# Experts of the second layer written out in the same program, their routing moved beside the second cross-attention

## The diff under test

The second cross-attention's slots take over the turning of the normalised tokens and the router's product, one sequence a slot, in free columns of its input bank. ScalarE copies both out. The choice of experts goes in groups of eight sequences. The expert stage stands in the same block and list of slots, written out, three expert steps a slot, and begins in the slot in which the cross-attention drains. The weights of a tile are turned in that tile's fifth step. The turned weights and `e_b2` are filled up with zeros to 128 rows, so that the bias products are 128x128x128. The routing's arithmetic (`lower`, `normalise`, `choose`) is as before, on half as many sequences at once.

```diff
+            def take_output(q):
+                act.wait_ge(expert["turned"], q + 1)
+                if q < NSEQ:
+                    act.activation(ctx_all[:, q, :], x_bank[:, P:2 * P], ACT.Copy).then_inc(expert["zT_ready"], 1)
+                if q > 0:
+                    act.activation(g["logits"][:, q - 1, :], x_bank[:, 2 * P:2 * P + EXPERTS], ACT.Copy).then_inc(
+                        expert["logits_ready"], 1)
...
+                    if within(i - 11, NSEQ + 1):
+                        take_output(i - 11)
...
+                    if q >= 11:
+                        pe.wait_ge(expert["zT_ready"], q - 10)
+                        pe.wait_ge(expert["logits_ready"], q - 11)
...
+            def turn_output(q):
+                wait(pe, "v_ready", min(q + 10, NSEQ - 1))
+                pe.wait_ge(expert["zT_ready"], min(q, NSEQ))
+                pe.wait_ge(expert["logits_ready"], max(q - 1, 0))
+                if q < NSEQ:
+                    wait(pe, "z_ready", q)
+                    last = pe.transpose(x_bank[:, P:2 * P], z_all[:, q, :], ident)
+                if q > 0:
+                    last = pe.matmul(x_bank[:, 2 * P:2 * P + EXPERTS], ctx_all[:, q - 1, :], g["e_gate_w"][:, :],
+                                     start=True, stop=True)
+                last.then_inc(expert["turned"], 1)
...
                         values(i - 3)
                         sums(i - 3)
+                    if within(i - 11, NSEQ + 1):
+                        turn_output(i - 11)
                     if within(i - 2, NSEQ):
...
-        @block.sync
-        def _(sp):
-            with sp.Fori(0, TILES) as t:
-                sp.wait_ge(y_used, t * ALL + ALL + 3)
-                of = bass.ds(GROUP * t, GROUP)
-                sp.dma_start(out[of, :, :].rearrange("b t d -> t b d"), x_all[:, of, :]).then_inc(stored, 16)
-            sp.wait_ge(stored, 16 * TILES)
...
-                if i:
-                    route(i - 1)
-            route(TILES - 1)
...
+        R = 8
+        LAG, FIRST, PER_SLOT = 2, NSEQ + 2, 3
...
+        g["logits"] = sb("logits", [P, NSEQ, E])
...
+        weightT = [sb(f"weightT{k}", [P, GROUP, P]) for k in range(2)]
...
+        def steps(i):
+            for k in range(PER_SLOT * (i - FIRST), PER_SLOT * (i - FIRST + 1)):
+                yield k, k // ALL, k % ALL
...
+                for r in range(NSEQ // R):
+                    if i == R * r + R + 12:
+                        lower(r)
+                    if i == R * r + R + 13:
+                        normalise(r)
+                    if i == R * r + R + 14:
+                        choose(r)
+                for k, t, e in steps(i):
+                    if within(k - LAG, TILES * ALL):
+                        add_to_x(k - LAG, (k - LAG) // ALL, (k - LAG) % ALL)
...
+            def raise_less(r):
+                act.wait_ge(s["less_ready"], r + 1)
+                act.activation(raised[r % 2][:, :, :], less[r % 2][:, :, :], ACT.Exp).then_inc(s["raised_ready"], 1)
...
+            def take_weights(t):
+                act.wait_ge(s["weightT_psum"], t + 1)
+                if t == 0:
+                    act.wait_ge(s["set_up"], 3)
+                if t >= 2:
+                    act.wait_ge(s["y_ready"], ALL * (t - 1))
+                act.activation(weightT[t % 2][0:ALL, :, :].rearrange("p n t -> p (n t)"), turn[0:ALL, :],
+                               ACT.Copy).then_inc(s["weightT_ready"], 1)
...
+                for r in range(NSEQ // R):
+                    if i == R * r + R + 12:
+                        raise_less(r)
+                for k, t, e in steps(i):
+                    if within(k, TILES * ALL):
+                        gelu(k, e)
+                        if e == 5:
+                            take_weights(t)
...
+            def hidden(k, t, e):
+                pe.wait_ge(s["zT_ready"], GROUP * (t + 1))
+                if k < 2:
+                    pe.wait_ge(narrow["max_ready"], 4 * NSEQ)
+                elif k == 2:
+                    pe.wait_ge(narrow["exp_done"], 8 * NSEQ - 3)
+                else:
+                    pe.wait_ge(s["hg_ready"], k - 2)
+                pe.matmul(hid[k % 3][:, :], w1[:, e, :], zT_all[:, GROUP * t:GROUP * (t + 1), :], start=True,
+                          stop=True).then_inc(s["hid_ready"], 1)
+            def turn_weights(t):
+                pe.wait_ge(s["weight_ready"], GROUP * t // R + 1)
+                pe.wait_ge(s["set_up"], 3)
+                if t == 0:
+                    pe.wait_ge(narrow["x_done"], 2 * NSEQ)
+                else:
+                    pe.wait_ge(s["weightT_ready"], t)
                 for j in range(GROUP):
-                    last = pe.transpose(turn[i % 2][:, j * P:(j + 1) * P], z_all[:, GROUP * i + j, :], ident)
-                last.then_inc(turn_ready, 1)
-                if i:
-                    route(i - 1)
-            route(TILES - 1)
-            for i in range(TILES):
-                if i % (TILES // 2) == 0:
-                    pe.wait_ge(weight_ready, i // (TILES // 2) + 1)
-                    pe.wait_ge(shared_one, 1)
-                if i >= 2:
-                    pe.wait_ge(weightT_all_ready, i - 1)
-                for j in range(GROUP):
-                    last = pe.transpose(turn[i % 2][0:ALL, j * P:(j + 1) * P], weight[:, GROUP * i + j, :], ident)
-                last.then_inc(weightT_psum, 1)
-            def hidden(t, e):
-                pe.matmul(hid[e % 3][:, :], w1[:, e, :], zT_all[:, bass.ds(GROUP * t, GROUP), :], start=True,
-                          stop=True).then_inc(hid_ready, 1)
-            def project(t, e):
-                pe.wait_ge(hg_ready, t * ALL + e + 1)
-                pe.wait_ge(y_used, t * ALL + e + 1)
+                    last = pe.transpose(turn[0:ALL, j * P:(j + 1) * P], weight[:, GROUP * t + j, :], ident)
+                last.then_inc(s["weightT_psum"], 1)
+            def project(k, t, e):
+                pe.wait_ge(s["hg_ready"], k + 1)
+                if k < 3:
+                    pe.wait_ge(narrow["exp_done"], 8 * NSEQ - 2 + k)
+                else:
+                    pe.wait_ge(s["y_used"], k - 2)
                 if e == E:
-                    pe.wait_ge(weightT_ready, t + 1)
+                    pe.wait_ge(s["weightT_ready"], t + 1)
                 for j in range(GROUP):
                     if e == E:
-                        pe.matmul(y[e % 3][:, j, :], weightT[:, j, :], b2[:, :], start=True, stop=False)
-                    last = pe.matmul(y[e % 3][:, j, :], hg[e % 3][:, j * P:(j + 1) * P], w2[:, e, :],
+                        pe.matmul(y[k % 3][:, j, :], weightT[t % 2][:, j, :], b2[:, :], start=True, stop=False)
+                    last = pe.matmul(y[k % 3][:, j, :], hg[k % 3][:, j * P:(j + 1) * P], w2[:, e, :],
                                      start=(e < E), stop=True)
-                last.then_inc(y_ready, 1)
-            def step(t):
-                for e in range(ALL):
-                    if within(t, TILES):
-                        hidden(t, e)
-                    if e >= LAG:
-                        if within(t, TILES):
-                            project(t, e - LAG)
-                    elif within(t - 1, TILES):
-                        project(t - 1, ALL + e - LAG)
-            run_steps(pe, step, TILES, 0, 1)
+                last.then_inc(s["y_ready"], 1)
+            def slot(i):
+                for k, t, e in steps(i):
+                    if within(k, TILES * ALL):
+                        hidden(k, t, e)
+                        if e == 4:
+                            turn_weights(t)
+                    if within(k - LAG, TILES * ALL):
+                        project(k - LAG, (k - LAG) // ALL, (k - LAG) % ALL)
+            return slot
...
-                                               (-4, NSEQ + 10, 0))):
+                                               (-4, NSEQ + 12, 0), (0, NSEQ + 28, 0))):
...
-            "e_b1": sb("e_b1", [P, EXPERTS + 1]), "e_b2": sb("e_b2", [EXPERTS + 1, P]),
+            "e_b1": sb("e_b1", [P, EXPERTS + 1]), "e_b2": sb("e_b2", [P, P]),
...
+            sp.wait_ge(g["set_up"], 3)
             for dst, src in rest:
                 sp.dma_start(dst, src).then_inc(g["rest_loaded"], 16)
...
-        stages += [narrow_stage(nc, g, narrow, False)]
+        stages += [narrow_stage(nc, g, narrow, False), expert_stage(nc, g, out, expert, narrow)]
...
                 load_masks(sp)
+                stages[-1]["sync"](sp)
...
-        expert_stage(nc, g, out)
```

More of the change, by code:

```diff
@@ L153, in narrow_stage @@
         glu, last_group = g["glu"], LAYERS * GROUPS
+        expert = g["expert"]
         if not first:
@@ L1512, in glu_stage, with expert_stage, sb, ps @@
     return {"vector": vector, "gpsimd": gpsimd, "scalar": scalar, "tensor": tensor}
-def expert_stage(nc, g, out):
+EXPERT_SEMS = ["turned", "zT_ready", "logits_ready", "biased_ready", "top_ready", "less_ready", "raised_ready", "total_ready",
```

(219 more changed lines are left out.)

9 lines of the change are left out of this document (6 added, 3 removed).

## What the kernel has to compute

```python
def _L1_ffn_ref(x, gate_w, gate_b, sw1, sb1, sw2, sb2, w1, b1, w2, b2):
    ...
    t = x.reshape(-1, Dm)
    shared = _gelu(t @ sw1 + sb1) @ sw2 + sb2
    probs = jax.nn.softmax(t @ gate_w + gate_b, axis=-1)
    topk_p, topk_i = jax.lax.top_k(probs, K)
    combine = jnp.zeros((T, E), t.dtype).at[jnp.arange(T)[:, None], topk_i].set(topk_p)
    h = _gelu(jnp.einsum('td,edf->etf', t, w1) + b1[:, None, :])
    y = jnp.einsum('etf,efd->etd', h, w2) + b2[:, None, :]
    routed = jnp.einsum('te,etd->td', combine, y)
    return (routed + shared).reshape(Bb, Ss, Dm)
...
x = x + _L0_xattn_ref(_layernorm(x, axis=-1), ctx_1024, ...)
x = x + _L0_ffn_ref(_layernorm(x, axis=-1), ...)
x = x + _L1_xattn_ref(_layernorm(x, axis=-1), ctx_1024, ctx_1024, mask_Bx1xSxS2_ik0, ...)
x = x + _L1_ffn_ref(_layernorm(x, axis=-1), ...)
```

## Baseline

| | |
|---|---|
| time, median of 3 runs | 1547.49 us (1547.3 to 1552.59) |
| time of the profiled execution | 1553.97 us |
| its span | 1552.2 us |
| granted TensorE clock, mean of the span | 0.969 |
| TensorE busy | 1443.8 us (93%) |
| VectorE busy | 1055.6 us (68%) |
| ScalarE busy | 948.3 us (61%) |
| GpSimd busy | 688.0 us (44%) |

### One profiled run, no edit

The page is one execution under the profiler, slowest core; times in us unless marked ns, Lnnn a source line. Parts: engine busy times, 40 slices in busy tenths (PEclk is TensorE's granted clock), DMA queues, the critical chain, the costliest instruction groups (busy, mean ns, idle before and its releaser), DMA issues. The chain is left out here.

```text
span 1552.2 us, 42538 instructions
## 1 busy us (share of the span) xinstructions
PE 1443.8 (93%) x16630; PEld 1032.6 (67%) x16630; DVE 1055.6 (68%) x2467; ACT 948.3 (61%) x2451; POOL 688.0 (44%) x837
## 2 busy tenths in 40 slices
PE   3999999979999997988999999798999999969999
PEld 2777777747777775555777767465677777656666
DVE  3677777668888886656888888575456555534545
ACT  1455555479889885337898888433556666524443
POOL 3454444379888884117888888211011110000000
PEclk9999999999999999998999999899899999959999
DMA  8100000000000000000000000022000000000000
GB/s 235 47 3 3 3 3 3 3 1 4 6 5 5 5 5 5 4 1 1 5 5 5 5 5 4 7 55 55 2 2 3 2 3 3 3 1 8 14 14 20
DMA packets 36252, 21.77 MB, mean 14 GB/s; under 512 B 13101, under 2 KB 35042, under 8 KB 35810
## 3 DMA queue, kind: packets, MB, share of 16 engines
q1 hardware_dynamic: 36066, 19.19, 4.7%
HBM read 12.91 MB, written 2.10 MB: 10 GB/s over the span
## 5 line engine op out<-in xcount | busy, mean ns | idle before, releaser
L1112 ACT ACTIVATE w_prob_l<-w_score_bank_l,w_bias_l,w_inv_norm_l 128x128 f32<-128x128 f32 x512 | 226.3, 470 | 5.6 <-DVE w_bias_l L974 5.5
L300 DVE TENSOR_REDUCE n_negmax<-n_s_bank 128x8 f32<-128x1024 f32 x128 | 156.0, 1219 | 100.8 <-PE n_s_bank L711 100.8
L1041 POOL TENSOR_TENSOR w_half_turn_l<-w_raw_l,w_rot_s_l 128x256 f32<-128x256 f32 x256 | 205.2, 831 | 38.1 <-ACT w_raw_l L1084 37.9
L1058 POOL TENSOR_TENSOR w_inv_norm_l<-w_clipped_l,minus_half 128x16 f32<-128x16 f32 x64 | 204.3, 3193 | 5.7 <-ACT w_prob_l L1112 0.6
L569 ACT ACTIVATE n_prob<-n_q_bank 128x512 f32<-128x512 f32 x256 | 135.3, 599 | 87.5 <-PE n_q_bank L751 87.5
L711 PE MATMUL n_s_bank<-n_qk,n_qm 32*128 32x128 f32 x2048 | 151.6, 287 | 0.9 <-DVE n_negmax L300 0.9
L711 PEld LDWEIGHTS n_s_bank<-n_qk,n_qm 32*128 32x128 f32 x2048 | 128.3, 191 | 26.7 <-issue 15.6
L1164 PE MATMUL w_qk_bank_l<-w_qkv,w_hT_l 128*128 128x512 f32 x256 | 124.1, 608 | 9.2 <-DVE w_rot_l L949 6.9
L970 DVE TENSOR_REDUCE w_negmax_l<-w_score_bank_l 128x8 f32<-128x1024 f32 x64 | 78.4, 1225 | 78.1 <-PE w_score_bank_l L1207 78.1
L1112 ACT ACTIVATION_READ_ACCUMULATOR w_prob_l<-w_score_bank_l,w_bias_l,w_inv_norm_l 128x1 f32 x512 | 111.5, 218 | 0.0
L1628 DVE SCALAR_TENSOR_TENSOR x_all<-x_y,x_weight,x_all 128x128 f32 x256 | 72.1, 344 | 54.9 <-PE x_y L1724 54.8
(11 more groups left out here) (208 smaller groups left out, 3575.9 us busy)
## 6 DMA issues: line engine op xcount, KB each, us to landing
x_all<-in_x SPq DMA_DIRECT2D x4, 512.0 KB, 7.4
ctx_all<-in_ctx SPq DMA_DIRECT2D x4, 512.0 KB, 7.2
mask<-in_mask SPq DMA_DIRECT2D x4, 512.0 KB, 7.4
out<-x_all SPq DMA_DIRECT2D x8, 256.0 KB, 2.3
before<-z_all SPq DMA_DIRECT2D x16, 127.0 KB
w_qkv<-in_L_ffn_wqkv SPq DMA_DIRECT2D x2, 768.0 KB
e_w<-in_L_ffn_w SPq DMA_DIRECT2D x2, 512.0 KB
mask<-neg_mask SPq DMA_DIRECT2D x2, 512.0 KB, 5.3
```

Of the source, the lines that this page charges most:

```text
L300: dve.tensor_reduce(negmax[q % 2][:, 8 * half:8 * half + 8], s_bank[:, :].rearrange("p (h k) -> p h k", h=8), AX.X, ALU.max, negate=True). ...
L1041: last = pool.tensor_tensor(half(half_turn, t), half(raw, 1 - t), table, ALU.mult)
L1058: pool.tensor_tensor(inv_norm[u][:, :], clipped[u][:, :], g["minus_half"][:, 0:2 * WH], ALU.pow).then_inc(s["inv_norm_ready"], 1)
L1112: last = act.activation(prob[u][:, slot, :], score_bank[:, slot * P:(slot + 1) * P], ACT.Exp, scale=inv_norm[u][:, head:head + 1], bias=bi ...
```

## Forecast, written ahead of the run

TensorE was taken to bound this end, busy in the second cross-attention and expert loop, starved between them. Terms: -45 - 3 - 12 + 8 + 8 + 5 = -39 us, so about 1508 us, range 1493 to 1521; faster 0.95.

## Timing with the edit

Change in run time: -2.3%.

| | before | after |
|---|---|---|
| time, median of 4 runs | 1548.93 us (1547.3 to 1552.59) | 1515.57 us (1512.91 to 1519.78) |
| ratio to before, 95% interval | | 0.9768 [0.9742, 0.9795] |
| time of the profiled execution | 1553.97 us | 1514.84 us |
| its span | 1552.2 us | 1513.1 us |
| granted TensorE clock, mean of the span | 0.969 | 0.981 |

A forecast was written before the change was run, and what follows sets the result against it.

The forecast's parts named there:

- The removed stretch: Between second cross-attention and expert loop: block boundary, eight turned tiles, router and weights' turning go, some 45 us, drain stays.
- the weights' turn: In the expert loop: four transposes a tile at 0.23 us each, about 1 us with waits, 8 us given back.
- VectorE's part: VectorE's router work and the Exp among the GELUs, with table changes, should hold TensorE up some 5 us in all.
- a gain in the clock that the forecast left out: TensorE's clock should stay up between cross-attention and expert loop; no size given, not in the sum.
- the drain's idle half: Idle TensorE time in the cross-attention's drain, partly filled with expert products, some 3 us gained.
- The bias products: Last expert of each tile: whole-tile products take 1.8 us instead of 3.3, 1.5 us less in eight tiles, 12 us.
- The longer turns of the cross-attention: In 24 running turns TensorE gets a transpose and a router product, an estimated 0.35 us each turn, 8 us.
- The feared wait for ScalarE's copies: Shared bank makes TensorE wait each cross-attention turn; 24 turns grow over 2 us, 50 us come back, 1558 us; slower 0.03.
- The half clock: Experiments' rival: the removed stretch was long since TensorE ran at half clock; filling gaps gives 25 us or more; no chance given.

## Looking back

### Why the prediction was right, and which terms were off

The time was forecast at 1508 us (1493 to 1521) and came out at 1515.57: right in direction and range, with a gain of 33.4 us where 39 was forecast. The mechanism was right too, but that the sum came so near is luck in part. The removed stretch gave 13 us less than its two terms; the weights' turn and VectorE's part cost 9.5 us less than theirs, and a gain in the clock that the forecast left out was 4.8 us in the traces.

**The main cause, in two parts.** The one: TensorE no longer stands through turning, router, choice and turned weights one behind the other. With the turning and routing moved beside the cross-attention alone, with the written-out expert steps still in a block of their own and the bias products over nine rows, the kernel took 1532.56 us against 1550.86 before, 18.3 us less. The other: bias products over whole tiles. They alone, in the kernel before, gave 1536.44 us, 14.4 us less; which of the two is the larger lies within the noise. Both together, still in two blocks, gave 1519.02 us. The single block added 3.4 us by the medians, within the noise, and 7.3 us by the traces.

**The removed stretch, forecast at -45 and another -3 us.** In the traces the time from the last input copy of the cross-attention to the first expert product fell from 61.1 to 21.4 us, by 39.7. Three steps failed. The drain was put until about 1354 us; in the trace before its last sums end at about 1356.6, and the drain of the changed kernel is as long. The end was put at the first GELU, at 1399.45 us, but the first expert product had started at 1397.19. And the drain's idle half was to be filled with expert products; they stand behind the last sums in TensorE's order, and none ran earlier.

**A term that the forecast lacked: the order where the stages meet.** VectorE summed the first expert before it divided the last sequence, TensorE stood 2.4 us behind that division and then ran at a lower clock (1.91 us for a pair of products that takes 0.86). From its first product to the end of its last the first tile took 3.9 us longer than before, although a tile had become 1.1 us shorter: 5.0 us lost. With the expert steps one slot later, which puts the division first, the part from the cross-attention's first input copy to the end was 3.3 us shorter. The kernel took 1506.95 us, but another 4.9 us of that trace's gain lie in earlier stages, which this doesn't touch. So the stretch brought 39.7 - 5.0 = 34.7 us, not 48: this is the mis-sized term.

**The bias products, forecast at -12 us.** Right: with nine rows put back a tile took 18.64 us instead of 17.10, 12.3 us for eight. Something came on top: in the loop before, TensorE's clock fell three times behind bias products, and four tiles, each counted from the end of one tile's last product to the next's, took 19.6, 19.9, 18.4 and 19.7 us instead of 18.20, 4.8 us in sum. After the change all steady tiles took 17.1 us. Whole-tile bias products are enough for that: with them alone, in the kernel before, no tile was longer than the others, and the time from the first expert product to the end fell from 155.0 to 137.7 us, by 17.3, about 12.3 and 4.8.

**The weights' turn in the loop, forecast at +8 us.** It was sized from 0.23 us a transpose in a stretch at half the clock. At full clock four take 0.44 us, 3.5 us for the eight tiles.

**The longer turns of the cross-attention, forecast at +8 us.** The two products were put at 0.35 us a turn. A turn grew from 8.32 to 8.62 us, 6.0 us up to the last one, and two tiles that still held such transposes and router products were 1.0 and 0.9 us longer: 7.9 us. The feared wait for ScalarE's copies didn't come: ScalarE had 1.28 us idle ahead of its input copy, after 1.52.

**VectorE's routing and the Exp among the GELUs, forecast at +5 us.** Nearly nothing. The turns in which VectorE chose experts are no longer than the others (8.61 to 8.62 us). In the expert steps ScalarE's two changes of table for one Exp look so:

```profile
1380.26 1.28 ACT L1711 ACT_TABLE_LOAD   x1
1381.56 0.26 ACT L1711 ACTIVATE x_raised<-x_less 128x64 f32<-128x64 f32 x1
1381.83 1.28 ACT L1715 ACT_TABLE_LOAD   x1
1383.13 1.27 ACT L1715 ACTIVATE x_hg<-x_hid,e_b 128x512 f32<-128x512 f32 x2
```

The GELUs fall 2.8 us behind, and then two follow each other at once. Since TensorE's first products run two steps ahead, its weight loads waited for a GELU only 1.5 us in all expert steps, as this row of the groups by line shows (busy us, mean ns, idle before):

```profile
L1777 PEld LDWEIGHTS x_y<-e_w,x_hg 128*128 128x128 f32 x576 | 76.6, 193 | 27.3 <-issue 25.7 <-ACT x_hg L1715 1.5
```

**The half clock.** It was not the cause of the stretch. With TensorE's gaps there filled by idle products the kernel before took 1550.46 us in the median, as without, and about 1541 in three of ten runs. In the trace of one of these, with a clock of 0.89 from 1360 to 1390 us instead of 0.50, the way from the first turned tile to the first GELU was 29.6 us instead of 36.1, of which 4.9 us were the idle products standing in the way: the clock was worth some 11 of the 40 us.

Added up: -34.7 - 12.3 - 4.8 + 3.5 + 7.9 = -40.4 us, and +1.9 us from a later first input copy, which the change doesn't explain, makes -38.5; the profiled executions differ by 39.1, the medians by 33.4.

### What to carry to other kernels

A stage that starts with serial preparation by other engines is best prepared beside the stage before it, one item a turn, where engines have idle time: 0.3 us a turn paid here for a stretch of 40 us. When two pipelines are put into one list, look at the few steps where they meet: an engine that takes the new stage's work first can hold the old stage's last item, and all that stands behind it in order; one slot of delay was faster here. And among products of full tiles, make a small one full with zeros if its shape is what makes the next weight load wait.

### What was not expected of the hardware

- A 9-row product between 128-row products costs 0.83 us with its neighbour, the same two over 128 rows 0.45 us: more rows, half the time.
- Behind such mixed products the granted clock fell now and then, though the profile has TensorE busy throughout: in three of eight tiles of the kernel before (0.93 in the mean of 1415 to 1485 us), and in one of eight in each of the three other traces with nine rows. In the four traces with whole tiles it did not fall once in the steady steps (1.00), in the loop or written out.
- A change of ScalarE's table cost 1.28 us and nothing else in the rows above: the Exp starts 0.02 us after the load ends. The Trainium skill's page "ScalarE: Activation LUTs", section "What ACT_TABLE_LOAD costs", gives 1283 ns for the load, and the trace agrees with 1.28 us; it adds a drain of about 1380 ns to each switch, which this trace doesn't show: from the start of the load to the start of the Exp it is 1.30 us.
- Products that only keep TensorE busy gained nothing in the median of ten runs (1550.46 us against 1550.70). In the one trace the clock was 0.89 from 1360 to 1390 us, where it was 0.50 without them, but 0.51 from 1371 to 1378 us, in most of which such products ran.
